# The last image's output projection in the four score banks, with the linear part projected by itself

## The chip, the cores and the metric

One core of a Trainium2 chip. The metric is device time in microseconds of one launch of the whole kernel, median of three runs: 2596.24 us before (2592.27 to 2600.5).

## The reference, cut to what matters

Three stages on four images of 192 channels and 1024 tokens: a four-way selective scan, an attention, and a mixture of experts. The change lies in the attention:

```python
# B = 4 images, N = 1024 tokens, C = 192, 6 heads of 32
attn = einsum('bhqd,bhkd->bhqk', q, k) * scale
scalattn = attn / N
a = relu(attn)
a = a / (sum(a, axis=-1) + 1e-5)
attn = alpha * a + (1.0 - alpha) * scalattn
out = einsum('bhqk,bhkd->bhqd', attn, v)          # heads are put side by side: B, N, C
t = t + out @ Wproj.T + bproj                     # then a layer norm and the experts
```

## The kernel before

The three stages and the norms between them are blocks that follow one another; each block ends with a barrier of all engines, and the attention's ends only when its last store has landed. Channels lie on partitions in two tiles, of 128 and 64 (`CT`), tokens in two halves of 512. TensorE computes the scores of one head and 128 keys into one of two `pscore` buffers of two banks each; ScalarE or VectorE takes the relu into `a`, and TensorE sums `a` with the values, beside columns of ones, into `pav`. After a pair of heads VectorE adds 1e-5 to the sums, takes the reciprocal and multiplies into `o`; the part that is linear in q (`lin`, by way of a k-v product) is added to `o` by GpSimd for the first four heads and by VectorE (`finish_heads`) for the last two. The projection is four jobs (two channel tiles, two halves) that share the two `pj` banks with the other jobs, and VectorE adds bias and residual to each. For images 0 to 2 this runs among the next image's heads; for the last image nothing else is left to run beside it.

Of the kernel before, what the change touches and what calls it, by code (L numbers as in the profile page):

```python
# [6 lines left out]
ALU = mybir.AluOpType  # L7
# [3 lines left out]
B, C, HH, WW = 4, 192, 32, 32  # L11
L = HH * WW
HALF = L // 2
# [3 lines left out]
CT = [(0, 128), (128, 64)]  # L17
# [14 lines left out]
DMA = 16  # L32
# [967 lines left out]
NH = 6  # L1000
HD = C // NH
KT = L // 128
NK = NH * KT
STEPS = NK // 2
# [5 lines left out]
PROJ_AT, KVD_AT, LIN_AT, KV_AT, QK_AT = 5, 9, 11, 12, 15  # L1010


def attention_phase(nc, io, xy, x1, x2, w_high, w_low):

    with ExitStack() as ctx:
        def sb(n, shape, dt=F32):
            return ctx.enter_context(nc.sbuf_tensor(n, shape, dt))

        def ps(n, shape):
            return ctx.enter_context(nc.psum_tensor(n, shape, F32))  # L1020

        def sem(n):
            return ctx.enter_context(nc.semaphore(n))

        wp = [sb(f"wp{i}", [n, C]) for i, (_, n) in enumerate(CT)]
        bp = [sb(f"bp{i}", [n, 1]) for i, (_, n) in enumerate(CT)]
        alpha = sb("alpha", [128, NH])
        lin_c = [sb(f"lin_c{i}", [n, 1]) for i, (_, n) in enumerate(CT)]

        xh, xl, xb = (sb(n, [128, L]) for n in ("xnh", "xnl", "xnb"))  # L1030
# [10 lines left out]
        raw = [sb(f"raw{i}", [128, HALF]) for i in range(2)]  # L1041
        den = sb("den", [128, HALF])
        rden = sb("rden", [128, HALF])
        o = [sb(f"o{i}", [n, L]) for i, (_, n) in enumerate(CT)]
        lin = [sb(f"lin{i}", [n, L]) for i, (_, n) in enumerate(CT)]
        xr = [sb(f"x1r{i}", [n, L]) for i, (_, n) in enumerate(CT)]
        pscore = [ps(f"pscore{i}", [128, L]) for i in range(2)]
# [3 lines left out]
        w_in, al_in, linc_done, set_done, xr_in = (sem(n) for n in (  # L1051
            "attn_w_loaded", "alpha_loaded", "linc_done", "attn_set_done", "xr_in"))
# [5 lines left out]
        s_full, relu_act, relu_dve, av_done, raw_done, den_done, rden_done, o_done, o_lin0, o_lin1, x2_stored = (sem(n) for n in (  # L1058
            "s_full", "relu_act", "relu_dve", "av_done", "raw_done", "den_done", "rden_done", "o_done", "o_lin0", "o_lin1",
            "x2_stored"))  # L1060
        block = ctx.enter_context(nc.Block())


# [2 lines left out]
        def jobs_at(g, slot):  # L1066

            b, m = divmod(g, STEPS)
            out = []
            if slot == 0:  # L1070
                if 1 <= b <= B and PROJ_AT <= m < PROJ_AT + 4:
                    out.append((b - 1, ("proj", *divmod(m - PROJ_AT, 2))))
                if b < B and KVD_AT <= m < KVD_AT + 2:
                    out.append((b, ("kvd", m - KVD_AT)))
                if b < B and LIN_AT <= m < LIN_AT + 4:
                    out.append((b, ("lin", *divmod(m - LIN_AT, 2))))
                if b + 1 < B and QK_AT <= m < QK_AT + 8:
                    out.append((b + 1, QK[m - QK_AT]))
            elif b + 1 < B and KV_AT <= m < KV_AT + KT:
                out.append((b + 1, ("kv", m - KV_AT)))  # L1080
            return out

        FIRST = [(0, kind) for kind in QK] + [(0, ("kv", t)) for t in range(KT)]
        TAIL = B * STEPS + PROJ_AT
        ORDER = FIRST + [job for g in range(TAIL + 4) for slot in range(2) for job in jobs_at(g, slot)]
        NUMBER = {job: number for number, job in enumerate(ORDER)}

        def full(job):
# [3 lines left out]
        def used(job):  # L1092

            return pj_used[NUMBER[job] % 2], NUMBER[job] // 2 + 1
# [8 lines left out]
        def bcols(b):  # L1103
            return slice(b * L, (b + 1) * L)


        @block.sync
        def _(sp):
            for i, (c0, n) in enumerate(CT):
                sp.dma_start(wp[i][:], io["wproj"][c0:c0 + n, :]).then_inc(w_in, DMA)  # L1110
                sp.dma_start(bp[i][:], io["bproj"][c0:c0 + n, :]).then_inc(w_in, DMA)
                sp.dma_start(lin_c[i][:], io["alpha_c"][c0:c0 + n, :]).then_inc(al_in, DMA)
            sp.dma_start(alpha[:], io["alpha"].to_broadcast([128, NH])).then_inc(al_in, DMA)

            def stack_head(head):

                b, h = divmod(head, NH)
                i, r = divmod(h * HD, 128)
                if h * HD % 128 == 0:
                    sp.wait_ge(q_low, b * 4 + i * 2 + 2)  # L1120
                    for half in range(2):
                        sp.wait_ge(*used((b, ("qk", 1, i, half))))
                if head >= SLOTS:
                    sp.wait_ge(s_full, (head - SLOTS + 1) * KT)
                for j in range(2):
                    for part in range(4):
                        t = (hi, lo)[part % 2 if j == 0 else part // 2]
                        sp.dma_start(stack[j][head % SLOTS][part * HD:(part + 1) * HD, :],
                                     t[j][i][r:r + HD, :]).then_inc(stacked[head % SLOTS], DMA)

            def load_x1(b):
                for i, (c0, n) in enumerate(CT):
                    sp.dma_start(xr[i][:], x1[b, c0:c0 + n, :]).then_inc(xr_in, DMA)

            def store_x2(b):
                for half in range(2):
                    sp.wait_ge(*used((b, ("proj", 1, half))))
                for i, (c0, n) in enumerate(CT):
                    sp.dma_start(x2[b, c0:c0 + n, :], xy[i][:, bcols(b)]).then_inc(x2_stored, DMA)

            for head in range(B * NH):
                stack_head(head)
                b, h = divmod(head, NH)
                if head == SLOTS - 1:
                    load_x1(0)
                elif h == NH - 2 and b:
                    store_x2(b - 1)
                    load_x1(b)
            store_x2(B - 1)
            sp.wait_ge(x2_stored, B * 2 * DMA)  # L1150


        @block.tensor
        def _(pe):
# [31 lines left out]
            def job(b, kind):  # L1186
# [3 lines left out]
                if number >= 2:  # L1190
                    pe.wait_ge(*used(ORDER[number - 2]))
                if kind[0] == "qk":
# [41 lines left out]
            for g in range(B * STEPS):  # L1234
# [6 lines left out]
                weighted(2 * g + 1)  # L1241
                for b, kind in jobs_at(g, 1):
                    job(b, kind)
            for g in range(TAIL, TAIL + 4):
                for b, kind in jobs_at(g, 0):
                    job(b, kind)


        @block.scalar
# [81 lines left out]
        def _(dve):  # L1331
            def tokens(b):

                n = CT[1][1]
                dve.wait_ge(xh_done, (b + 1) * 2)
                nc.vector.tensor_tensor(xb[n:2 * n, :].bitcast(F32R), xy[1][:, bcols(b)], xb[0:n, :], ALU.subtract).then_inc(xb_done, 1)
# [46 lines left out]
            def relu(n):  # L1383
                if n % KT in DVE_KT:
                    dve.wait_ge(s_full, n + 1)
                    if n >= 4:
                        dve.wait_ge(av_done, n - 3)
                    nc.vector.tensor_scalar(a[n % 4][:], pscore[n % 2][:], 0.0, None, ALU.max).then_inc(relu_dve, 1)  # L1388
# [4 lines left out]
            def normalise(pair, step):  # L1393
# [12 lines left out]
                else:  # L1406
                    dve.wait_ge(rden_done, (pair + 1) * 2)
                    for g, half in PAIR:
# [5 lines left out]
                                                       alpha[q:q + HD, h:h + 1], rden[r:r + HD, :],  # L1414
                                                       ALU.mult, ALU.mult).then_inc(o_done, 1)

            def finish_heads(b):
                dve.wait_ge(o_done, (b + 1) * NH * 2)
                for half in range(2):
                    dve.wait_ge(*used((b, ("lin", 1, half))))  # L1420
                nc.vector.tensor_tensor(o[1][:], o[1][:], lin[1][:], ALU.add).then_inc(o_lin1, 1)

            for b, kind in FIRST:
                job(b, kind)
            for g in range(TAIL + 5):
                if g < B * STEPS:
                    relu(2 * g)
                    relu(2 * g + 1)
                if g:
                    for slot in range(2):  # L1430
                        for b, kind in jobs_at(g - 1, slot):
                            job(b, kind)
                if g >= KT:
                    pair, step = divmod(g - KT, KT)
                    if step < 4 and pair < B * NH // 2:
                        normalise(pair, step)
                if g and g % STEPS == 4 and g // STEPS <= B and g >= STEPS:
                    finish_heads(g // STEPS - 1)
                if g % STEPS == TOKENS_AT and g // STEPS + 1 < B:
                    tokens(g // STEPS + 1)  # L1440


E = 4
# [408 lines left out]
```

## Time and profile before

| | us |
|---|---|
| median of three runs | 2596.24 |
| the profiled execution | 2601.42 |
| its span | 2599.6 |
| TensorE busy in the span | 2274.9 |
| last product of the last head, to the last residual of the attention | 1932.73 to 1959.49 |
| first matmul of the norm that follows | 1964.04 |

The lines of the page on the clock and on the busy shares, in 40 slices of 65 us; the tail of the attention lies in the 30th and 31st:

```profile
PE   7988899877899788997767489999984999999998
DVE  4789999999999999999997544554543311111111
PEclk9988999999999999999998589999995999999999
```

Each digit is a tenth of the slice (busy share, or the granted clock of TensorE as a share of full speed). The span is that of the profiled execution alone.

### The profile page before, as it was taken

To read this page: it belongs to the slowest core of one execution; us is meant where nothing else is said; L and a number is where in the kernel's file an instruction comes from. 1 tells how busy PE (TensorE), PEld (TensorE's weight loads), DVE (VectorE), ACT (ScalarE), POOL (GpSimd) and SP (SyncE) were. 2 spreads that over 40 slices of the span, in tenths; PEclk is the share of its full clock that TensorE was granted. 3 is DMA by queue.
4 is the path that set the end of the run, shared out by engine and by line. 5 is a ranking of instruction groups with operands and counts; after the bars stand their busy time and mean duration, and the time that the engine had idled before them with its cause. 6 is when DMAs were issued, how large, how long until landed. Compare 5 with 4: busy or idle time off the path is not lost. (4 is left out here: it accounts for less than half of the span.)

```text
span 2599.6 us, 26844 instructions
## 1 busy us (share of the span) xinstructions
PE 2274.9 (88%) x9522; PEld 992.9 (38%) x9522; DVE 1680.8 (65%) x1272; ACT 1065.6 (41%) x1195; POOL 1298.1 (50%) x550
## 2 busy tenths in 40 slices
PE   7988899877899788997767489999984999999998
PEld 3432243322433223332221045455430455555554
DVE  4789999999999999999997544554543311111111
ACT  2445454454554455554443544454433221112111
POOL 0689999899998999989994210000002100000000
PEclk9988999999999999999998589999995999999999
DMA  3211111221111211112212142322403011010100
GB/s 88 51 39 41 33 41 35 57 57 33 41 35 45 65 37 41 33 41 57 50 33 62 49 96 49 89 65 57 102 20 101 24 40 49 25 49 24 45 27 12
DMA packets 43315, 126.06 MB, mean 48 GB/s; under 512 B 11241, under 2 KB 12201, under 8 KB 42793
## 3 DMA queue, kind: packets, MB, share of 16 engines
q1 hardware_dynamic: 43176, 124.32, 19.3%
q8 instruction: 75, 1.23, 0.2%
q14 instruction: 64, 0.52, 0.1%
HBM read 32.99 MB, written 9.50 MB: 16 GB/s over the span
## 5 line engine op out<-in xcount | busy, mean ns | idle before, releaser
L704 POOL TENSOR_TENSOR hc<-hst,bc 128x1024 f32<-128x1024 f32 x384 | 909.1, 2388 | 114.1 <-DVE hst L641 111.0
L641 DVE TENSOR_TENSOR_SCAN hst<-pda,dbu 128x1024 f32<-128x1024 f32 x384 | 874.3, 2277 | 7.6 <-DVE dbu L632 6.6
L495 ACT ACTIVATE pda<-pda,a_neg 128x1024 f32<-128x1024 f32 x384 | 416.2, 1086 | 434.2 <-PE pda L328 431.0
L632 DVE TENSOR_TENSOR dbu<-pdtu,bc 128x1024 f32<-128x1024 f32 x384 | 460.9, 1200 | 57.1 <-PE pdtu L315 56.6
L328 PE MATMUL pda<-pdt,sel 128*128 128x512 f32 x768 | 293.3, 464 | 112.9 <-DVE hst L641 112.2
L315 PE MATMUL pdtu<-pdu,sel 128*128 128x512 f32 x768 | 314.1, 491 | 59.8 <-DVE dbu L632 57.8
L356 PE MATMUL py<-hc,ssum 128*32 128x256 f32 x3072 | 348.8, 526 | 15.0 <-POOL hc L704 14.4
L1742 DVE SCALAR_TENSOR_TENSOR termA<-pA,b,gA 128x1024 f32<-128x1024 f32 x16 | 20.5, 1284 | 462.7 <-PE pB L1607 451.6
L1649 ACT ACTIVATE hid<-ph,b 128x1024 f32<-128x1024 f32 x96 | 107.0, 1114 | 452.8 <-PE ph L1591 452.8
L328 PEld LDWEIGHTS pda<-pdt,sel 128*128 128x128 f32 x768 | 120.8, 198 | 371.4 <-DVE hst L641 268.6
L302 PE MATMUL pz<-xy,wbc 128*128 (+1 forms) x480 | 222.9, 551 | 6.4 <-issue 1.6
L315 PEld LDWEIGHTS pdtu<-pdu,sel 128*128 128x128 f32 x768 | 133.8, 201 | 198.1 <-DVE dbu L632 154.1
L1179 PE MATMUL pav<-a,vx 128*64 128x512 f32 x768 | 193.5, 604 | 0.0
L1281 ACT ACTIVATE a<-pscore 128x1024 f32<-128x1024 f32 x144 | 144.2, 1022 | 107.3 <-PE pscore L1166 106.6
L1604 PE MATMUL pA<-hid,w 128*128 128x512 f32 x384 | 182.4, 597 | 0.5 <-DVE gp L1686 0.5
L1591 PE MATMUL ph<-xh,w1h 128*128 (+1 forms) x384 | 161.3, 420 | 22.9 <-DVE xh L1679 18.9
L1591 PE MATMUL ph<-xh,w1l 128*128 (+1 forms) x384 | 151.4, 394 | 0.0
L1327 POOL TENSOR_TENSOR o<-o,lin 128x1024 f32<-128x1024 f32 x4 | 9.5, 2375 | 253.0 <-DVE o L1413 253.0
L1388 DVE TENSOR_SCALAR a<-pscore 128x1024 f32<-128x1024 f32 x48 | 58.6, 1220 | 116.9 <-PE pscore L1166 116.5
L356 PEld LDWEIGHTS py<-hc,ssum 128*32 128x32 f32 x3072 | 65.3, 111 | 170.0 <-issue 128.0
L302 PEld LDWEIGHTS pz<-xy,wbc 128*128 128x128 f32 x480 | 81.4, 199 | 103.8 <-issue 78.4
L1591 PEld LDWEIGHTS ph<-xh,w1h 128*128 128x128 f32 x384 | 72.5, 189 | 112.4 <-issue 94.3
(217 smaller groups left out, 2506.6 us busy)
## 6 DMA issues: line engine op xcount, KB each, us to landing
pdt<-tH SPq DMA_DIRECT2D x48, 256.0 KB, 3.6
pdt<-tL SPq DMA_DIRECT2D x48, 256.0 KB, 4.3
pdu<-spW SPq DMA_DIRECT2D x48, 256.0 KB, 4.3
pdu<-spL SPq DMA_DIRECT2D x48, 256.0 KB, 3.9
stack<-hi SPq DMA_DIRECT2D x64, 128.0 KB, 2.4
stack<-lo SPq DMA_DIRECT2D x64, 128.0 KB, 2.4
gA<-gates_scratch SPq DMA_DIRECT2D x16, 512.0 KB, 4.2
udup<-xy SPq DMA_DIRECT2D x24, 256.0 KB, 4.6
```

Source lines behind the costliest of these rows:

```text
L302: mm = nc.tensor.matmul(out, wbc[i][:, k, j, :, :], x_cols(i, b + nb, k, 2 * half + q), start=(i == 0), stop=(i == 1))
L315: last = nc.tensor.matmul(pdtu[:, half * HALF:(half + 1) * HALF], sel[:, 2 * s + cg, :].bitcast(F32R), pdu[pair][:, ki, half * HALF:(half ...
L328: last = nc.tensor.matmul(pda[u % 2][:, half * HALF:(half + 1) * HALF], sel[:, 2 * s + cg, :].bitcast(F32R), pdt[pair][:, ki, half * HALF: ...
L356: last = nc.tensor.matmul(py[32 * g:32 * g + 32, q * (HALF // 2):(q + 1) * (HALF // 2)], ssum[:, s, :], v, start=False, stop=(q == 1 and p ...
L495: nc.scalar.activation(pda[u % 2][:], pda[u % 2][:], ACT.Exp, scale=a_neg[:, g:g + 1]).then_inc(decay_done, 1)
L632: nc.vector.tensor_tensor(dbu[u % 3][:], pdtu[:], bc[:, k, 0, :], ALU.mult).then_inc(dbu_done, 1)
L641: nc.vector.tensor_tensor_scan(o(hst[u % NH_ST]), o(pda[u % 2]), o(dbu[u % 3]), 0.0, ALU.mult, ALU.add).then_inc(scan_done, 1)
L704: nc.gpsimd.tensor_tensor(hc[u % N_HC][:], hst[u % NH_ST][:], bc[:, k, 1, :], ALU.mult).then_inc(hc_done, 1)
L1179: last = nc.tensor.matmul(pav[head % 2][half * 64:half * 64 + 64, :], vx[b % 2][:, t, h, :], a[n % 4][:, half * HALF:(half + 1) * HALF], s ...
L1281: nc.scalar.activation(a[n % 4][:], pscore[n % 2][:], ACT.Relu).then_inc(relu_act, 1)
L1591: last = nc.tensor.matmul(ph[:, half * HALF:(half + 1) * HALF], w[:, e, t * 128:(t + 1) * 128].bitcast(F32R), x[:, bass.ds(b * L + half * ...
L1604: nc.tensor.matmul(pA[e % 2][:, half * HALF:(half + 1) * HALF], w2[:, e, t, 0:128], hid[n % 3][:, half * HALF:(half + 1) * HALF], start=(t ...
```

## The change

Only the last image's tail is rewritten. The last two heads (pair 11) are normalised one at a time: the first of them in VectorE's round 93 of 96, the second when all rounds are over, each with one reciprocal of 64 x 512 in place of two of 128 x 256 for the pair. `lin[1]` is no longer added to `o[1]`; it is multiplied with `wp[1]` and summed in the banks. The four banks of `pscore` each hold one job. TensorE first issues the four products with `o[0]`, then the four with `lin[1]`, and after a wait for the last head the four with `o[1]`: twelve calls in place of eight. VectorE adds bias and residual bank by bank, with semaphores of their own. The jobs of the other images stay in their rounds and banks.

```diff
@@ jobs_at @@
-                if 1 <= b <= B and PROJ_AT <= m < PROJ_AT + 4:
+                if 1 <= b < B and PROJ_AT <= m < PROJ_AT + 4:
                     out.append((b - 1, ("proj", *divmod(m - PROJ_AT, 2))))
@@ the order of the jobs @@
-        TAIL = B * STEPS + PROJ_AT
-        ORDER = FIRST + [job for g in range(TAIL + 4) for slot in range(2) for job in jobs_at(g, slot)]
+        LAST_PAIR = B * NH // 2 - 1
+        ORDER = FIRST + [job for g in range(B * STEPS) for slot in range(2) for job in jobs_at(g, slot)]
@@ sync: store_x2 @@
+                if b == B - 1:
+                    sp.wait_ge(last_added, 4)
+                else:
+                    for half in range(2):
+                        sp.wait_ge(*used((b, ("proj", 1, half))))
@@ tensor @@
-            for g in range(TAIL, TAIL + 4):
-                for b, kind in jobs_at(g, 0):
-                    job(b, kind)
+            def last_projection():
+                pe.wait_ge(o_lin0, B)
+                for half in range(2):
+                    pe.wait_ge(*used((B - 1, ("lin", 1, half))))
+                for x, part, first, last in ((0, o[0], True, False), (1, lin[1], False, False), (1, o[1], False, True)):
+                    if last:
+                        pe.wait_ge(o_done, B * NH * 2)
+                    for i, (c0, m) in enumerate(CT):
+                        for half in range(2):
+                            mm = nc.tensor.matmul(pscore[i][0:m, half * HALF:(half + 1) * HALF], wp[x][:, c0:c0 + m],
+                                                  part[:, half * HALF:(half + 1) * HALF], start=first, stop=last)
+                            if last:
+                                mm.then_inc(last_full, 1)
+            last_projection()
@@ vector @@
+            def normalise_one(g):
+                pair = LAST_PAIR
+                dve.wait_ge(raw_done, pair * 2 + g + 1)
+                for half in range(2):
+                    q = half * 2 * HD
+                    r = (2 * g + half) * HD
+                    nc.vector.tensor_scalar(den[r:r + HD, :], raw[g][q + HD:q + 2 * HD, :], 1e-5, None,
+                                            ALU.add).then_inc(den_done, 1)
+                dve.wait_ge(den_done, pair * 4 + 2 * (g + 1))
+                r = 2 * g * HD
+                nc.vector.reciprocal(rden[r:r + 2 * HD, :], den[r:r + 2 * HD, :]).then_inc(rden_done, 1)
+                dve.wait_ge(rden_done, pair * 2 + g + 1)
+                ...
+                    nc.vector.scalar_tensor_tensor(o[i][c:c + HD, half * HALF:(half + 1) * HALF], raw[g][q:q + HD, :],
+                                                   alpha[q:q + HD, h:h + 1], rden[r:r + HD, :],
+                                                   ALU.mult, ALU.mult).then_inc(o_done, 1)
+            def last_residual():
+                dve.wait_ge(xr_in, B * 2 * DMA)
+                for i, (_, m) in enumerate(CT):
+                    for half in range(2):
+                        dve.wait_ge(last_full, 2 * i + half + 1)
+                        cols = slice((B - 1) * L + half * HALF, (B - 1) * L + (half + 1) * HALF)
+                        nc.vector.scalar_tensor_tensor(xy[i][:, cols], pscore[i][0:m, half * HALF:(half + 1) * HALF], bp[i][:],
+                                                       xr[i][:, half * HALF:(half + 1) * HALF], ALU.add, ALU.add).then_inc(last_added, 1)
-            for g in range(TAIL + 5):
+            for g in range(B * STEPS + 1):
                 if g < B * STEPS:
                     relu(2 * g)
                     relu(2 * g + 1)
                 ...
-                    if step < 4 and pair < B * NH // 2:
+                    if step < 4 and pair < LAST_PAIR:
                         normalise(pair, step)
-                if g and g % STEPS == 4 and g // STEPS <= B and g >= STEPS:
+                if g == B * STEPS - KT // 2 + 1:
+                    normalise_one(0)
+                if g and g % STEPS == 4 and g >= STEPS:
                     finish_heads(g // STEPS - 1)
                 ...
+            normalise_one(1)
+            last_residual()
```

## Rows read from the trace of the kernel before

**Rows 1.** Timeline, head 22's copy, VectorE's last relu: start, length, engine, line, idle before.
```profile
1922.08 0.60 ACT L1287 ACTIVATE raw<-pav 128x512 f32<-128x512 f32 x1 [1.32 <-PE pav L1179]
...
1926.19 1.23 DVE L1388 TENSOR_SCALAR a<-pscore 128x1024 f32<-128x1024 f32 x1 [4.72 <-PE pscore L1166]
```

**Rows 2.** Timeline, last pair normalised and last image projected.
```profile
1933.41 1.77 DVE L1400 TENSOR_SCALAR den<-raw 32x512 f32<-32x512 f32 x4 [5.99 <-ACT raw L1287]
...
1938.61 3.06 DVE L1413 SCALAR_TENSOR_TENSOR o<-raw,alpha,rden 32x512 f32<-32x512 f32 x4
...
1943.07 15.64 PE L1226 MATMUL pj<-o,wp 128*128 128x512 f32 x16 [10.34 <-DVE o L1421]
...
1958.75 0.74 DVE L1380 SCALAR_TENSOR_TENSOR xy<-pj,bp,x1r 64x512 f32<-64x512 f32 x1 [3.05 <-PE pj L1226]
```

**Rows 3.** Timeline, one projection job of image 2 (two calls, four instructions), among heads.
```profile
1650.75 2.07 PE L1226 MATMUL pj<-o,wp 128*128 128x512 f32 x4
```

**Rows 4.** Windows on the tail: stretch, length, busy (count) per engine, granted clock, DMA.
```profile
1935.00:1945.00 10.00, 1.93 (x2) 0.50 (x2) 7.73 (x8) 0.00 (x0) 0.00 (x0) 0.65 0.00 0
```

More of the change, by code:

```diff
@@ L1060, in attention_phase @@
             "x2_stored"))
+        last_full, last_added = sem("last_full"), sem("last_added")
         block = ctx.enter_context(nc.Block())
@@ L1135, in store_x2 @@
             def store_x2(b):
-                for half in range(2):
-                    sp.wait_ge(*used((b, ("proj", 1, half))))
+                if b == B - 1:
[3 more added lines that the diff above has]
+                        sp.wait_ge(*used((b, ("proj", 1, half))))
                 for i, (c0, n) in enumerate(CT):
@@ L1415, in normalise @@
                                                        ALU.mult, ALU.mult).then_inc(o_done, 1)
+            def normalise_one(g):
[10 more added lines that the diff above has]
+                dve.wait_ge(rden_done, pair * 2 + g + 1)
+                h = 2 * (pair % (NH // 2)) + g
+                i, c = divmod(h * HD, 128)
+                for half in range(2):
+                    q = half * 2 * HD
+                    r = (2 * g + half) * HD
+                    nc.vector.scalar_tensor_tensor(o[i][c:c + HD, half * HALF:(half + 1) * HALF], raw[g][q:q + HD, :],
[4 more added lines that the diff above has]
+                for i, (_, m) in enumerate(CT):
+                    for half in range(2):
+                        dve.wait_ge(last_full, 2 * i + half + 1)
+                        cols = slice((B - 1) * L + half * HALF, (B - 1) * L + (half + 1) * HALF)
+                        nc.vector.scalar_tensor_tensor(xy[i][:, cols], pscore[i][0:m, half * HALF:(half + 1) * HALF], bp[i][:],
+                                                       xr[i][:, half * HALF:(half + 1) * HALF], ALU.add, ALU.add).then_inc(last_added, 1)
             def finish_heads(b):
```

## The prediction

> After the last head's products end at 1932.73 us, no engine has anything beside one serial chain: copy of raw, normalisation, addition of lin, projection, residual, store, barrier. All of it lies on the path, and what follows starts later or earlier with it.
>
> Before, VectorE's normalisation of the pair starts at 1933.41, its multiplications end at 1941.67, and the projection starts at 1943.07 [rows 2]. TensorE has been idle for 10.34 us by then, and its granted clock over these ten microseconds is 0.65, so it has fallen to 1.2 GHz [rows 4]. The eight calls therefore take 15.64 us, 1.95 us each, where two calls at the full clock took 2.07 us [rows 2, 3]. The last residual ends at 1959.49 [rows 2].
>
> After: normalising head 22 can start at 1922.7 [rows 1] and takes about half of 1.77 and of 3.06 us and a whole reciprocal of 3.4 us (the gap in rows 2), some 5.9 us. It stands ahead of VectorE's last relu, which moves from 1926.2 to about 1928.6 [rows 1]; TensorE needs it, and I estimate that the last product ends 1.4 us later, at 1934.1. Head 23 then needs 0.7 us for its copy and 5.9 us, so o[1] is ready at 1940.8. Meanwhile TensorE runs eight calls with o[0] and lin[1]; it has not been idle, so they run at the full clock, about 1 us each [rows 3], to 1942.0. The last four calls end at 1946.0, and the last residual, 0.74 us [rows 2], at 1946.8. Against 1959.49 this saves 12.7 us. The store, the barrier and the norm are the same and only start earlier.
>
> The strongest way to the other side: the norm and the experts behind the barrier get the full clock later after their start than before. Some 30 us more at 1.2 GHz in TensorE-bound work would cost 15 us and give 2599 us.
>
> From the median of 2596.24 us I subtract 12.7 us: 2583.5 us, range 2577 to 2590. Chances: faster by over 0.3% 0.88, within 0.3% 0.10, slower by over 0.3% 0.02.

## The result, and the profile after

The heads of the four images are counted 0 to 23. Head 22's copy is ScalarE's copy of that head's sums out of `pav` into `raw`, and the tail is the stretch from its start to the end of the attention's last residual.

| | before | after |
|---|---|---|
| median of 20 runs, us | 2593.74 (2582.84 to 2600.5) | 2578.28 (2568.36 to 2586.96) |
| span of the profiled execution, us | 2599.6 | 2573.7 |
| start of head 22's copy, us | 1922.08 | 1911.50 |
| from there to the end of the last residual | 37.41 | 24.15 |
| from there to the norm's first matmul | 41.96 | 28.66 |
| from the norm's first matmul to the end | 635.6 | 633.5 |

The ratio of the times is 0.9942, with a 95% interval of 0.9931 to 0.9954: 0.58% faster, 15.5 us by the medians. (Three runs gave the 2596.24 us shown earlier; with twenty the kernel before is at 2593.74.)

The two spans differ by 25.9 us, and only a part of that is the change. 10.6 us of it already stand before head 22's copy, and they arose ahead of the attention: its first score product starts at 1526.8 in the one and 1516.2 in the other, and from there to head 22's copy both take 395.3 us. From the copy to the norm's first matmul the change takes 13.3 us away. The 2.0 us left behind the norm's first matmul are not the change's: seven other kernels run below took 633.0 to 633.5 us there, the one with the old tail too. The execution profiled before was the long one: it fell back to 1.2 GHz for most of 4 us among the experts' first products, as a window of it shows (the number behind POOL's count is the granted clock), which the others did not.

```profile
2043.80:2047.80 4.00, 4.00 (x6) 1.29 (x8) 3.23 (x8) 1.87 (x3) 0.00 (x0) 0.57 0.00 0
```

Every tail below, therefore, is measured from the start of head 22's copy.

The page of the kernel after, its lines on busy shares and clock in 40 slices:

```profile
PE   7987899877898778998876589999994999999998
DVE  4799998999999999999997535554554210111111
PEclk9998999989999999999889589999995999999999
```

One slice is 64 us wide, so the tail hardly shows here; the clock's dip at slice 31 is the norm's in both. The timeline of the kernel after, with start, length, engine, line, and the idle time before:

```profile
1911.50 0.60 ACT L1305 ACTIVATE raw<-pav 128x512 f32<-128x512 f32 x1 [1.32 <-PE pav L1183]
1912.14 0.87 DVE L1442 TENSOR_SCALAR den<-raw 32x512 f32<-32x512 f32 x2 [1.25 <-ACT raw L1305]
...
1913.04 3.35 DVE L1446 RECIPROCAL rden<-den 64x512 f32<-64x512 f32 x1
...
1916.42 1.51 DVE L1453 SCALAR_TENSOR_TENSOR o<-raw,alpha,rden 32x512 f32<-32x512 f32 x2
...
1917.97 1.22 DVE L1406 TENSOR_SCALAR a<-pscore 128x1024 f32<-128x1024 f32 x1
...
1919.24 0.73 PE L1170 MATMUL pscore<-stack 128*128 128x512 f32 x2 [1.14 <-DVE a L1406]
...
1923.49 3.85 PE L1259 MATMUL pscore<-o,wp 128*128 128x512 f32 x8
1923.61 0.60 ACT L1305 ACTIVATE raw<-pav 128x512 f32<-128x512 f32 x1 [2.57 <-PE pav L1183]
...
1927.27 3.84 PE L1259 MATMUL pscore<-lin,wp 64*128 64x512 f32 x8
...
1928.53 1.51 DVE L1453 SCALAR_TENSOR_TENSOR o<-raw,alpha,rden 32x512 f32<-32x512 f32 x2
...
1931.04 3.84 PE L1259 MATMUL pscore<-o,wp 64*128 64x512 f32 x8
...
1934.05 1.60 DVE L1464 SCALAR_TENSOR_TENSOR xy<-pscore,bp,x1r 64x512 f32<-64x512 f32 x2 [0.25 <-PE pscore L1259]
```

A call is one `nc.tensor.matmul` of the program, and the profile shows two instructions for it, so each row of eight is four calls. Head 22 is normalised ahead of the last relu, which starts 6.5 us after the copy where it stood 4.1 us after it [rows 1]; a score product waits for it, and head 23's copy starts 12.1 us after head 22's, where it was 10.7. The first eight calls run while VectorE normalises head 23. That is done at 1930.04, and TensorE finishes the eight at 1931.03, so the last four calls follow without a gap. They take 3.84 us, where the eight calls of before took 15.64 [rows 2]. The clock in windows:

```profile
1919.90:1931.00 11.10, 11.10 (x33) 3.33 (x32) 5.68 (x5) 1.62 (x2) 0.00 (x0) 1.00 0.00 0
1931.00:1934.90 3.90, 3.87 (x9) 1.12 (x8) 2.25 (x3) 0.00 (x0) 0.00 (x0) 1.00 0.00 0
1934.90:1937.50 2.60, 0.00 (x0) 0.00 (x0) 0.74 (x1) 0.00 (x0) 0.00 (x0) 1.00 0.38 154
1937.50:1940.10 2.60, 0.00 (x0) 0.00 (x0) 0.09 (x2) 0.00 (x0) 0.00 (x0) 0.50 0.56 148
```

It is 1.00 (2.4 GHz) to the end of the projection and falls to 0.50 (1.2 GHz) 2.6 us after it, where it costs the projection nothing. In the kernel before it had fallen 5 us ahead of the projection, and it stayed down through all eight calls:

```profile
1938.10:1943.00 4.90, 0.00 (x0) 0.00 (x0) 4.66 (x6) 0.00 (x0) 0.00 (x0) 0.50 0.00 0
1943.00:1958.70 15.70, 15.63 (x16) 3.14 (x16) 2.24 (x3) 0.00 (x0) 0.00 (x0) 0.50 0.00 0
```

### The profile page after: what moved, and what is told of

Read it like the earlier page. It is cut to its first block and busy times, and to the rows that moved or that the text cites. A ratio compares the mean times of both kernels' runs of the same rounds, so it can differ in the third digit from the quotient of the medians.

```text
span 2573.7 us, 26851 instructions
## 1 busy us (share of the span) xinstructions
PE 2259.1 (88%) x9530; PEld 985.9 (38%) x9530; DVE 1682.5 (65%) x1271; ACT 1065.6 (41%) x1195; POOL 1297.9 (50%) x550
```

## The experiments

All times of a tail are from the start of head 22's copy to the end of the last residual: 37.41 us before, 24.15 after. Each is read from one profiled execution of its kernel. The ratios are of the whole kernel's times to those of the kernel before, run beside it; 4 us of tail are only 0.15% there, about as much as half of an interval, so a ratio by itself does not tell apart two kernels whose tails differ by less.

### The old tail with TensorE kept busy

```diff
+            pe.wait_ge(o_lin0, B)
+            for n in range(9):
+                nc.tensor.matmul(pscore[0][:, (n % 2) * HALF:(n % 2 + 1) * HALF], wp[0][:, 0:128],
+                                 o[0][:, (n % 2) * HALF:(n % 2 + 1) * HALF], start=True, stop=True)
             for g in range(TAIL, TAIL + 4):
```

> The kernel before, with nine float32 products of 128 x 512 (results never read) that TensorE runs into the first score buffer between the last head's last product and the projection. All lengths are from the start of the copy of head 22's sums; before the change the last residual ended at 37.4 us and the norm's first matmul stood at 42.0, after it at 24.2 and 28.7. Theory A (the gain of 13.3 us is the clock, kept by the early products, and four calls instead of eight after the last head): the eight calls stay where they are but take about 0.97 us each instead of 1.95, so the last residual ends near 29.6, 7.8 us sooner than before, at a granted clock of 1.00. Rival B (the gain is VectorE's shorter chain and the four separate banks; the calls are as slow as they are because two banks are shared): 15.6 us for the eight calls again, last residual at 37.4.

Measured: a tail of 35.68 us, and a ratio of 0.9985 (0.9973 to 0.9996). Timeline and windows:

```profile
1927.86 7.99 PE L1246 MATMUL pscore<-o,wp 128*128 128x512 f32 x18
...
1938.27 13.91 PE L1226 MATMUL pj<-o,wp 128*128 128x512 f32 x16 [2.42 <-DVE o L1425]
```
```profile
1935.90:1938.20 2.30, 0.00 (x0) 0.00 (x0) 2.16 (x3) 0.00 (x0) 0.00 (x0) 1.00 0.00 0
1938.20:1940.20 2.00, 1.93 (x4) 0.59 (x4) 0.00 (x0) 0.00 (x0) 0.00 (x0) 0.98 0.00 0
1940.20:1952.20 12.00, 11.98 (x13) 2.14 (x12) 2.24 (x3) 0.00 (x0) 0.00 (x0) 0.50 0.00 0
```

Both theories miss with their times. The first two calls, at 2.4 GHz, took 1.93 us in the shared banks, the 0.96 us a call of the changed kernel, so the price of a call is the clock's and not the shared banks'. But a gap of 2.42 us was left, the clock fell 1.9 us into the calls, and it stayed down for the other 12 us although TensorE never paused. The clock at the start of the projection was not enough.

### Only o[0]'s products early

```diff
-((0, o[0], True, False), (1, lin[1], False, False), (1, o[1], False, True))
+((0, o[0], True, False), (1, o[1], False, True))
-                        pe.wait_ge(o_done, B * NH * 2)
+                        pe.wait_ge(o_lin1, B)
-                if g == B * STEPS - KT // 2 + 1:
-                    normalise_one(0)
-            normalise_one(1)
+            for step in range(4):
+                normalise(LAST_PAIR, step)
+            finish_heads(B - 1)
             last_residual()
```

> The changed kernel with both of its savings on VectorE taken back: the last two heads are normalised together after the rounds, and lin[1] is added to o[1] by VectorE; of the projection, the four products with o[0] stay early and four come last, in four banks. From the start of the copy of head 22's sums, o[1] is ready at 20.9 us, and TensorE is idle from 14.5 on, 6.3 us. Theory A: if the clock falls in that gap, the last four calls take 7.8 us and the last residual ends at 29.6; if it is kept, 3.9 us and 25.7. So between 7.8 and 11.7 us of the 13.3 come back without the VectorE parts. Rival B: without the VectorE parts little is left, the last residual ends past 33.

Measured: 29.05 us, ratio 0.9961 (0.9947 to 0.9974). The clock fell in the gap, 5.0 us after the early calls had ended, and the last four calls ran at 1.2 GHz:

```profile
1930.87 7.38 PE L1259 MATMUL pscore<-o,wp 64*128 64x512 f32 x8 [6.47 <-DVE o L1471]
```
```profile
1924.40:1930.80 6.40, 0.00 (x0) 0.00 (x0) 6.24 (x7) 0.00 (x0) 0.00 (x0) 0.89 0.00 0
1930.80:1938.30 7.50, 7.38 (x8) 1.90 (x8) 2.27 (x5) 0.00 (x0) 0.00 (x0) 0.50 0.00 0
```

8.36 of the 13.26 us are there with neither of the VectorE parts: four of the eight calls have left the end (15.64 to 7.38 us). Theory A holds in its first branch, near its lower bound of 7.8 us.

### Last two heads together again

```diff
-                if g == B * STEPS - KT // 2 + 1:
-                    normalise_one(0)
-            normalise_one(1)
+            for step in range(4):
+                normalise(LAST_PAIR, step)
             last_residual()
```

> The changed kernel with one part undone: the last two heads are normalised together after the rounds, as before the change. TensorE's last product comes 1.1 us sooner (no relu waits), o[1] is ready at 19.6 us from the start of the copy of head 22's sums instead of 18.5, and TensorE has done its eight early calls at 18.3 instead of 19.5. Theory A: last residual at 24.4, within 0.4 us of the changed kernel's 24.2, as TensorE was the last to be ready there. Rival B (heads apart save their VectorE time): 26.5 or later.

Measured: 27.80 us, ratio 0.9957 (0.9940 to 0.9974). Timeline and windows:

```profile
1932.91 3.84 PE L1259 MATMUL pscore<-lin,wp 64*128 64x512 f32 x8
...
1938.20 7.38 PE L1259 MATMUL pscore<-o,wp 64*128 64x512 f32 x8 [1.45 <-DVE o L1431]
```
```profile
1936.80:1938.10 1.30, 0.00 (x0) 0.00 (x0) 1.27 (x2) 0.00 (x0) 0.00 (x0) 0.99 0.00 0
1938.10:1945.60 7.50, 7.38 (x8) 1.91 (x8) 2.29 (x4) 0.00 (x0) 0.00 (x0) 0.50 0.00 0
```

The last four calls start at 19.64 us, 0.1 us behind the changed kernel's 19.54, as theory A had it; but there is now a gap of 1.45 us, the clock fell in it, and the calls take 7.38 us in place of 3.84. So the tail is 3.65 us longer. Theory A's 24.4 us is missed, and the number lies where rival B put it, but the time is that of the clock and not VectorE's own.

### lin[1] added on VectorE again

```diff
-((0, o[0], True, False), (1, lin[1], False, False), (1, o[1], False, True))
+((0, o[0], True, False), (1, o[1], False, True))
-                        pe.wait_ge(o_done, B * NH * 2)
+                        pe.wait_ge(o_lin1, B)
+            finish_heads(B - 1)
             last_residual()
```

> The changed kernel with one part undone: lin[1] is added to o[1] by VectorE (1.2 us) and the four products with lin[1] are gone; heads apart, o[0] early. o[1] is ready at 19.9 us from the start of the copy of head 22's sums; TensorE is idle from 15.7 on, 4.1 us. Theory A: if the clock is kept, the last residual ends at 24.7, 0.5 us after the changed kernel's 24.2, so that the four calls with lin[1] buy little but the clock; if it falls in the gap, 28.6. Rival B: the addition on VectorE alone is what the separate products save, 25.4 at either clock.

Measured: 28.00 us, ratio 0.9953 (0.9938 to 0.9968). The last calls start at 19.85 us, after a gap of 4.02, and again run at 1.2 GHz:

```profile
1927.53 7.38 PE L1259 MATMUL pscore<-o,wp 64*128 64x512 f32 x8 [4.02 <-DVE o L1471]
```

Theory A's second branch. Each of the two parts, undone alone, costs 3.7 to 3.9 us; both undone cost 4.9. The two costs don't add up, because each part undone leaves a gap, and in these traces one gap was enough to lose the clock.

### Only o[0]'s products early, and the gap filled

The kernel of the second experiment with seven products that nobody reads:

```diff
+                        for n in range(7):
+                            nc.tensor.matmul(pj[0][:], wp[0][:, 0:128], o[0][:, 0:HALF], start=True, stop=True)
                         pe.wait_ge(o_lin1, B)
```

> The kernel with only o[0]'s products early, heads together and lin[1] added by VectorE, in which TensorE was idle 6.5 us ahead of the last four calls; the granted clock fell in that gap, they took 7.38 us, and the last residual ended at 29.05 us from the start of the copy of head 22's sums. Now seven float32 products whose results nobody reads fill the gap, so that TensorE works without a break. Theory A' (what the two VectorE parts of the change bring is mostly that TensorE has no gap, and so keeps 2.4 GHz for the last four calls): clock 1.00 up to the end of the calls, 3.85 us for them, last residual at about 25.8, only 1.6 us behind the changed kernel's 24.15. Rival B' (the clock falls a certain time after the heads' products end, whatever float32 products follow, as in the run with heads together, where it fell 1.3 us into a gap; the changed kernel was merely done in time): the clock falls by 19.5 again, 7.4 us for the calls, last residual at 29.3.

Measured: 25.51 us, ratio 0.9947 (0.9928 to 0.9966). Timeline and window:

```profile
1921.34 6.28 PE L1257 MATMUL pj<-o,wp 128*128 128x512 f32 x14
...
1927.88 3.84 PE L1261 MATMUL pscore<-o,wp 64*128 64x512 f32 x8 [0.26 <-DVE o L1473]
```
```profile
1927.80:1931.80 4.00, 3.84 (x8) 1.12 (x8) 2.31 (x5) 0.00 (x0) 0.00 (x0) 1.00 0.00 0
```

Useless products that fill the gap give 3.54 of the 4.90 us that heads apart and the separate linear part bring together. Theory A' holds and B' falls. The 1.36 us left are VectorE's: it is ready so much later that the last calls start at 20.89 us and not at 19.54. The 3.54 us come from one profiled execution of each kernel; the ratios, 0.9961 and 0.9947, differ the same way, but their intervals overlap. The other traces of this case agree: the clock fell ahead of the calls on the last operand, or among them, in the seven kernels in which TensorE had a gap of 1.45 us or more there, and it stayed at 2.4 GHz through them in the two without.

### All twelve calls late

```diff
-                    if last:
+                    if first:
                         pe.wait_ge(o_done, B * NH * 2)
```

> The changed kernel with one part undone: all twelve projection calls wait for the last head. Heads apart, lin[1] by itself and four banks stay. o[1] is ready at 18.5 us from the start of the copy of head 22's sums and TensorE is idle for 6.7 us ahead of it. Theory A' (the gain needs the products to be early: it is TensorE time moved out of the end and its clock kept): the clock falls in the gap, the twelve calls take 1.9 us each, 23 us, and the last residual ends at about 42.5, 5 us later than before the change. Rival B (VectorE's shorter chain and separate banks carry the gain): the last residual ends ahead of the 37.4 of before, at 31 if the clock is kept.

Measured: 32.75 us, ratio 0.9980 (0.9960 to 0.9999). Timeline and windows:

```profile
1939.89 5.75 PE L1259 MATMUL pscore<-o,wp 128*128 128x512 f32 x8 [6.63 <-DVE o L1453]
1945.57 3.84 PE L1259 MATMUL pscore<-lin,wp 64*128 64x512 f32 x8
1949.33 3.84 PE L1259 MATMUL pscore<-o,wp 64*128 64x512 f32 x8
```
```profile
1939.80:1943.88 4.08, 3.99 (x5) 1.46 (x6) 0.00 (x0) 0.00 (x0) 0.00 (x0) 0.50 0.00 0
1943.88:1953.20 9.32, 9.29 (x20) 2.52 (x18) 2.25 (x3) 0.00 (x0) 0.00 (x0) 1.00 0.00 0
```

Being early is worth 8.6 us (32.75 to 24.15). But theory A's 42.5 us were far off, and by its number rival B is met: the tail ends ahead of the 37.41 of before. The reason is not the rival's. The clock had fallen in the gap and was back 4.0 us into the calls, when two of them were over, whereas it never came back through 15.64 us of calls in the kernel before [rows 2]. What differs is the order: part by part here (all four products with `o[0]`, then those with `lin[1]`, then those with `o[1]`), bank by bank there (all products of one bank, then the next).

### The same twelve late calls, bank by bank

```diff
-                for x, part, first, last in (...):
-                    for i, (c0, m) in enumerate(CT):
-                        for half in range(2):
+                for i, (c0, m) in enumerate(CT):
+                    for half in range(2):
+                        for x, part, first, last in (...):
```

The diff is cut: the wait for the last head stands ahead of the loops, and the signal to VectorE comes after each bank's third product.

> The kernel with all twelve calls late, the same calls at the same place, but issued bank by bank (o[0], lin[1], o[1] for each of the four banks) instead of part by part. With the calls part by part TensorE was idle 6.6 us, the clock had fallen, and it was back at 2.4 GHz 3.6 us into the calls: 13.3 us for twelve, last residual at 32.75 us from the start of the copy of head 22's sums. Theory C (the order decides whether the clock comes back: 128-row and 64-row products in turn, as in the kernel before, leave it at 1.2 GHz): 1.95 us for each call, 23.3 us, last residual at about 42.7, and a median some 5 us above that of before. Rival D (the order does nothing, the clock comes back some microseconds into any such calls, and the 15.64 us of the profiled execution before were chance): last residual at about 32 to 34, as VectorE can begin on the first banks sooner, and a median some 5 us below that of before.

Measured: 41.92 us, ratio 1.0015 (1.0003 to 1.0028). The window over the twelve calls:

```profile
1932.70:1955.30 22.60, 22.46 (x24) 5.38 (x24) 2.32 (x4) 0.00 (x0) 0.00 (x0) 0.50 0.00 0
```

Theory C holds. The same calls after the same gap of 6.63 us take 22.5 us bank by bank and 13.3 us part by part. It is no chance of one execution: the two ratios to the kernel before, 1.0015 and 0.9980, differ by 0.35%, 9.1 us, as the two tails do (9.2), and their intervals do not overlap. (The 3.6 us named in the expectation are 4.0: the clock is at 0.50 up to 1943.88, and the calls had started at 1939.89.)

## Why the prediction was right, and where it missed

The times here are those of the tail, from the start of head 22's copy (the copy of that head's sums out of `pav`) to the end of the last residual: 37.41 us before, 24.15 after. A call is one `nc.tensor.matmul` of the projection.

The main cause: what stood alone on TensorE at the end of the attention were eight projection calls at 1.2 GHz, 15.64 us, and now are four at 2.4 GHz, 3.84 us. That is 11.8 of the 13.3 us that the tail has lost; the other 1.45 us come from the start of those calls, 19.54 us after head 22's copy where the projection had started at 20.99. VectorE, with one head to normalise at the end and `lin[1]` not to be added, had the last operand ready still sooner, at 18.54, and TensorE was busy until 19.54. By parts: with only `o[0]`'s products early, in four banks, and all of VectorE's old work put back, the tail is 29.05 us instead of 37.41, which is 8.4 us; the last two heads normalised one at a time and the linear part multiplied by itself give the last 4.9 us, of which 3.5 is the clock. With all twelve calls behind the last head the tail is 32.75 us, though heads, banks and linear part are as in the change. Not tried: the old eight calls, late as before, in four banks and in the order that brings the clock back. An estimate from the twelve late calls, which took 13.28 us, less four of 0.96 us, gives 9.4 us for them in place of 15.64, so that a large part of the gain may be had that way too. The early products need the four banks in any case, to keep their sums open.

- **The whole path moves with the tail.** Forecast, and so it was: store, barrier and start of the norm take 4.5 us after the last residual in both kernels, and the norm and what follows take 633.5 us, where seven other kernels took 633.0 to 633.5. The 635.6 us of the kernel before have 4 us at mostly 1.2 GHz in them that none of the others shows.
- **Head 22 first costs 1.4 us.** Normalising head 22 ahead of the last relu was forecast to push the last relu back and TensorE's end by 1.4 us. Measured: head 23's copy starts 12.1 us after head 22's in place of 10.7.
- **The last operand ready 18.7 us after head 22's copy.** Measured 18.54. The halves of the sums and multiplications (0.87 and 1.51 us) and the reciprocal of 3.35 us were as read from the rows of before.
- **Eight early calls of about 1 us at the full clock, and four more.** They took 7.54 and 3.84 us, 0.94 to 0.96 us a call, so the tail shrank by 13.3 us and not by 12.7. That TensorE keeps 2.4 GHz because it has no gap is what the traces show: with only `o[0]`'s products early and VectorE's old work put back, the last four calls took 7.38 us after a gap of 6.47 us, and 3.84 us once useless products filled the gap. The forecast took the full clock for sure, and there was some luck in it, as it had little to spare. VectorE was ready 1.0 us ahead of TensorE. With the last two heads normalised together, and nothing else undone, the last calls started 1.45 us after TensorE had run dry, they ran at 1.2 GHz, and the tail was 3.65 us longer.
- **The reason given for the old 1.95 us a call was only half of it.** The prediction put it to the 10.34 us of idle ahead. The idle time brings the clock down, but the order of the calls kept it there. Twelve calls held back behind the last head, after 6.63 us of idle, were back at 2.4 GHz after 4.0 us when issued part by part (all products with `o[0]` first, which sum over 128 rows, then those with `lin[1]` and `o[1]`, over 64), and stayed at 1.2 GHz for all 22.5 us when issued bank by bank (the three products of one bank, then the next bank's). The old eight calls go bank by bank, 128 and 64 rows in turn; that their order is what kept them down is inferred from these twelve, as no run issued the old eight in another order. Nine useless products ahead of the old projection brought it only 1.7 us: a gap of 2.42 us was left, the clock fell 1.9 us into the calls, and it stayed down for the other 12. The sum was not hurt, since the rows had the right price for the old order. The Trainium skill says in TensorE: Matmul & The Clock Gate, section What's actually happening, that "the default state is throttled, and activity releases the throttle". The calls issued part by part agree with that; the ones issued bank by bank don't: TensorE was busy for 22.46 of 22.60 us and the clock stayed at 1.2 GHz.
- **The other side.** The norm and the experts might have got the full clock later. They did not: it was back to stay 58.8 us after the norm's first matmul, where it had been 59.4 before (but for the 4 us named above). In between it was back for one short spell in the profiled execution after, and for two in the one before.
- **The time.** 2583.5 us was forecast and 2578.28 measured. 2.5 us of the difference are the base: three runs of the kernel before had a median of 2596.24, twenty have 2593.74. Another 0.6 us is the tail. The saving by the medians is 15.5 us (11.9 to 17.9 by the interval of the ratio), which holds the 13.3 us of the tail; the 2.2 us between the two were not found in a trace.

## What to carry to other kernels

At the end of a stage, look for products whose operands are ready and sum them into free banks while another engine makes the last operand; they cost little there, even when they are more in all (here twelve calls for eight, and the last ones waited 1.0 us for TensorE). Time them so that TensorE is the last to be ready: here 1 us to spare one way kept 2.4 GHz and 1.45 us of gap the other way nearly doubled the last calls (3.84 to 7.38 us), so that normalising the last two heads apart, which saves VectorE itself about 1 us, was worth 3.7. And where a burst must start at 1.2 GHz, try its calls in another order before adding work to warm it.

## What was not expected of the hardware

- From the end of TensorE's work to the fall of the granted clock it took 5.3 us in the kernel before, 5.0, 3.8 (in two kernels), 3.5, 2.6 and 1.4 us in others, and 1.3 us with the last two heads normalised together. With useless products ahead of the old projection the clock was still up after 2.42 us of idle and fell 1.9 us later, among the calls. These traces do not say how long a gap may safely be.
- Float32 calls without a break left the clock at 1.2 GHz for 22.5 us when one product over 128 rows and two over 64 came in turn, while with the four products over 128 rows one after the other it was back after 4.0 us, when two of them were over. The turns themselves are not needed for it to stay down: four calls over 64 rows, each in another bank, had 1.2 GHz for all of their 7.38 us in three kernels. Whether it is the rows, the columns or the changing of weights that decides was not tried.
- Normalising the last two heads apart, and multiplying `lin[1]` by itself in place of adding it, are each worth 1.1 to 1.3 us when the other is undone too (tails of 27.80 and 28.00 us with one undone, 29.05 with both). Undone alone they cost 3.7 and 3.9 us each.
